# A fused two-layer attention and expert kernel: packed loads, bias rows on TensorE, queries in two cuts, earlier turns of the output, a float32r gather

## The diff under test

- The 16 early loads become 5 on the SyncE queue and one short one on the ScalarE queue: x with the mask, the context with the key weights, the query weights with both gate weights, the value weights, and the context by heads. All biases and gains come as one row on one partition.
- That row is spread over the tokens by a product with a tile that is 1 in partition 0 and 0 elsewhere (`spread`), which also starts the sum of the key and query projections and of the last router's logits. The value bias is added to x instead, by GpSimd.
- Queries are split and turned in two cuts, 4 heads and 12 heads, where it was 8 and 8. The first scores wait for 4 heads, and the turns of the other groups lie between scores.
- The turned outputs of the first three groups of heads are taken in the last steps of the attention loop, and the moments of the layernorm behind attention are taken for each part of the columns as it is added.
- Ahead of the experts the tokens are only centred on VectorE; the factor 1/std goes into the two float32r parts of the tokens and into the scale of the exponential.
- The gather multiplies one-hots in float32r with high and low parts of the tokens, four experts and then four, where it was two and then six in float32.
- The last scatter goes to banks of its own by token tile, and the earlier ones are added to x ahead of it.
- Some copies and memsets change their engine.

The core of the diff:

```diff
+FIRST = 4
...
+TURN_O = (18, 19, 21)
+TURN_Q = (1, 3, 5)
+WARM_START, WARM, WARM_ROUND = 9, 3, 3
...
-TWO_HALVES = (slice(0, NH // 2), slice(NH // 2, NH))
+FIRST_REST = (slice(0, GH), slice(GH, NH))
...
+        xn2_p, onehot = [sb(f"xn2_{p}", [P, TT, D], F32R) for p in ("hi", "lo")], sb("onehot", [P, TT, NE, CAP], F32R)
...
+        def high(eng, layer, what, src, nat, places, heads):
+
+            eng.tensor_copy(part(nat, places[0], heads), src[:, heads]).then_inc(A[layer][what + "_h"], 1)
...
+        def rest_of(eng, layer, what, src, rest, nat, places, cut, heads):
+
+            eng.wait_ge(A[layer][what + "_h"], cut + 1)
+            eng.tensor_tensor(rest[:, heads], src[:, heads], part(nat, places[0], heads), ALU.subtract).then_inc(A[layer][what + "_r"], 1)
...
+        def middle_low(eng, chain, layer, what, rest, nat, places, cut, heads):
+
+            _, _, mid, _, lo = places
+            eng.wait_ge(A[layer][what + "_r"], cut + 1)
+            chain.then(eng.tensor_copy(part(nat, mid, heads), rest[:, heads]))
+            eng.tensor_tensor(part(nat, lo, heads), rest[:, heads], part(nat, mid, heads), ALU.subtract).then_inc(A[layer][what + "_lo"], 1)
...
                 ORDER.append(("A", n // GH, n % GH))
-                if 0 < n < LAG:
-                    ORDER.append(("W", 0, 0))
+                if n in TURN_Q:
+                    ORDER.append(("Q", 1 + TURN_Q.index(n), 0))
+                elif n < LAG:
+                    ORDER.append(("W", n, 0))
...
+                if n in TURN_O:
+                    ORDER.append(("O", TURN_O.index(n), 0))
...
-        ORDER += [("O", 0, 0), ("O", 1, 0), ("V", NG - 1, 0), ("O", 2, 0), ("O", 3, 0)]
+        ORDER += [("V", NG - 1, 0), ("O", 3, 0)]
...
-            sp.dma_start(ctxT_s[:], ctxT).then_inc(loaded["ctxT"], 16)
-            sp.dma_start(wk_s[:], wk).then_inc(loaded["wk"], 16)
-            sp.dma_start(xs[:], x).then_inc(loaded["x"], 16)
-            sp.dma_start(bk_s[:], bk.partition_broadcast(P)).then_inc(loaded["bk"], 16)
-            sp.dma_start(wq_s[:], wq).then_inc(loaded["wq"], 16)
-            sp.dma_start(maski[:], mask).then_inc(loaded["mask"], 16)
-            for dst, src in ((graw[:, 0:2], g_xattn), (graw[:, 2:4], g_ffn)):
-                sp.dma_start(dst, src.partition_broadcast(P)).then_inc(loaded["gains"], 16)
-            for dst, src in ((bq_s, bq), (bv_s, bv)):
-                sp.dma_start(dst[:], src.partition_broadcast(P)).then_inc(loaded["bias"], 16)
+            sp.dma_start(xm_s[:], xm).then_inc(loaded["xm"], 16)
+            sp.dma_start(ck_s[:], ck).then_inc(loaded["ck"], 16)
+            sp.dma_start(wqg_s[:], wqg).then_inc(loaded["wqg"], 16)
             sp.dma_start(wv_s[:], wv).then_inc(loaded["wv"], 16)
-            sp.dma_start(gw0[:], gate0).then_inc(loaded["gate0"], 16)
             sp.dma_start(ctx_s[:], ctx).then_inc(loaded["ctx"], 16)
-            sp.dma_start(gw1[:], wg1).then_inc(loaded["gate1"], 16)
...
+            act.dma_start(vecs[0:1, :], vectors).then_inc(loaded["vecs"], 16)
+            act.wait_ge(tg_ps, 1)
+            act.activation(tg[:], bank(SPREAD)[:, 0:4], ACT.Tanh).then_inc(tg_ready, 1)
...
+            q_hi = part(q_nat, Q_PLACES[0], ALL_HEADS[0])
+            copies(0, "q", q_hi, rq, q_nat, Q_PLACES, FIRST_REST[:1])
+            copies(0, "q", q_hi, rq, q_nat, Q_PLACES, FIRST_REST[1:], 1)
+            take_k(0, TURN[2], 2)
+            take_q(0, 1)
+            take_k(0, TURN[3], 3)
+            take_q(0, 2)
             act.wait_ge(tg_ready, 1)
...
+            act.wait_ge(rs_ok[1], 1)
+            for t in range(TT):
+                act.activation(xn2_p[HI][:, t, :], xn2[:, t, :], ACT.Copy, scale=rs[1][:, 1, t:t + 1]).then_inc(xn2_hi, 1)
...
+            for t in range(TT):
+                act.activation(lg[:, t, :], lg[:, t, :], ACT.Exp, scale=rs[1][:, 1, t:t + 1]).then_inc(ex_ok, 1)
...
+            def first_queries(layer, src):
+
+                high(dve, layer, "q", src, q_nat, Q_PLACES, FIRST_REST[0])
+                rest_of(dve, layer, "q", src, rq, q_nat, Q_PLACES, 0, FIRST_REST[0])
+                middle_low(dve, chain, layer, "q", rq, q_nat, Q_PLACES, 0, FIRST_REST[0])
+                high(dve, layer, "q", src, q_nat, Q_PLACES, FIRST_REST[1])
+                take_q(layer, 0)
+                rest_of(dve, layer, "q", src, rq, q_nat, Q_PLACES, 1, FIRST_REST[1])
...
+                        if g == 0 and h == 0:
+                            middle_low(dve, chain, layer, "q", rq, q_nat, Q_PLACES, 1, FIRST_REST[1])
+                        if g == 0 and h == 1:
+                            take_k(layer, 1)
...
+                stats = 2 * layer + 1
+                take_o(0)
+                take_o(1)
                 add_output(*OUT_PARTS[0])
-                take_o(NG - 1)
-                for g0, n in OUT_PARTS[1:]:
-                    add_output(g0, n)
-                dve.wait_ge(a["x_ok"], len(OUT_PARTS))
+                take_o(2)
+                columns(stats, 0)
+                add_output(*OUT_PARTS[1])
+                take_o(3)
+                columns(stats, 1)
+                add_output(*OUT_PARTS[2])
...
+            high(dve, 0, "k", projected(KEYS_PS), k_nat, K_PLACES, ALL_HEADS[0])
+            rest_of(dve, 0, "k", projected(KEYS_PS), rk, k_nat, K_PLACES, 0, ALL_HEADS[0])
+            middle_low(dve, chain, 0, "k", rk, k_nat, K_PLACES, 0, ALL_HEADS[0])
+            dve.wait_ge(q_ps, 1)
+            first_queries(0, projected(QUERIES_PS))
...
-            moments(1)
-            norm(1, lambda t: xn2[:, t, :])
+            for t in range(TT):
+                dve.wait_ge(mv_ok[1], t + 1)
+                dve.tensor_scalar(xn2[:, t, :], xs[:, t, :], mv[1][:, t, 0:1], None, ALU.subtract).then_inc(xn_ok[1], 1)
...
-            for e0, e1_ in ((0, 2), (2, NE)):
+            for e0, e1_ in ((0, FIRST), (FIRST, NE)):
...
-            dve.wait_ge(down_ps, CHUNKS)
-            dve.wait_ge(scat_ps, NPAIR - 2)
-            dve.tensor_copy(y_s[:, (NPAIR - 1) % 2, :], bank(DOWN)[:, 0:D]).then_inc(y_ok, 1)
-            dve.wait_ge(scat_ps, NPAIR)
+            dve.wait_ge(scat_ps, NPAIR - 1)
             dve.tensor_tensor(xs[:], xs[:], bank(SCATTER).rearrange("p (t d) -> p t d", t=TT), ALU.add).then_inc(x2_ok, 1)
             dve.wait_ge(x2_ok, 1)
-
-
-            moments(2)
+            dve.wait_ge(down_ps, CHUNKS)
+            dve.tensor_copy(y_s[:, (NPAIR - 1) % 2, :], bank(DOWN)[:, 0:D]).then_inc(y_ok, 1)
+            got = []
+            for t in range(TT):
+                dve.wait_ge(scat_ps, NPAIR + t)
+                dve.tensor_tensor(xs[:, t, :], xs[:, t, :], bank(HT[t])[:, 0:D], ALU.add).then_inc(x2_ok, 1)
+                dve.wait_ge(x2_ok, t + 2)
+                got.append(chain.add(dve.bn_stats(st[2][:, t, 0, :], xs[:, t, :])))
+            for t in range(TT):
...
+                    elif what == "Q":
+                        turn_q(layer, g)
...
+            def spread(dst, first, n, start=True):
+
+                return pe.matmul(dst, ones_row[:], vecs[:, first:first + n], start=start, stop=not start, skip_group_check=True)
...
+            def project(b, src, w, t):
+
                 for d in range(DT):
-                    last = pe.matmul(bank(SCORE_K[t])[:, first:first + D], ctxT_s[:, d, t * P:(t + 1) * P], w[:, d, :],
-                                     start=(d == 0), stop=(d == DT - 1))
-                last.then_inc(ready, 1)
-
...
+            spread_tokens(KEYS_PS, D)
...
-                        last = pe.matmul(bank(GATHER[d])[:, e0 * CAP:e1_ * CAP], xn2[:, t, d * P:(d + 1) * P],
-                                         onehot[:, t, e0:e1_, :].rearrange("p e s -> p (e s)"), start=(t == 0), stop=(t == TT - 1))
+                        for p in (HI, LO):
+                            last = pe.matmul(bank(GATHER[d])[:, e0 * CAP:e1_ * CAP], xn2_p[p][:, t, d * P:(d + 1) * P],
+                                             onehot[:, t, e0:e1_, :].rearrange("p e s -> p (e s)"), start=(t == 0 and p == HI),
+                                             stop=(t == TT - 1 and p == LO))
...
+                if pair == NPAIR - 1:
+                    for t in range(TT):
+                        pe.matmul(bank(HT[t])[:, 0:D], gated_t[:, t, pair, :], y_s[:, pair % 2, :], start=True, stop=True).then_inc(scat_ps, 1)
+                    return
```

More of the change, by code:

```diff
@@ L132, in build_program @@
         xn3, xn3T = xn, xnT
-        st = [sb(f"st{i}", [P, TT, 6]) for i in range(4)]
+        st = [sb(f"st{i}", [P, TT, (1, len(OUT_PARTS))[i % 2], 6]) for i in range(4)]
         mv = [sb(f"mv{i}", [P, TT, 2]) for i in range(4)]
@@ L162, in build_program @@
         n_hot = TT * NE * CAP
[L163 removed]
+        gated = place[0][:, 0:n_hot].rearrange("p (t e s) -> p t e s", t=TT, e=NE)
         h_s = place[1][:, 0:2 * HALF].rearrange("p (a b) -> p a b", a=2)
@@ L359, in _ @@
                 ready()
-            for v in v_aug:
```

(94 more changed lines are left out.)

313 lines of the change are left out of this document (166 added, 147 removed).

## The computation

```python
x = x + tanh(g_xattn[0]) * L0_xattn(layernorm(x), ctx, ctx, mask, Wq, bq, Wk, bk, Wv, bv)  # 16 heads of 16
x = x + tanh(g_ffn[0])   * L0_ffn(layernorm(x), gate_w, w_gate, w_up, w_down)   # 8 experts, each takes its top 64 tokens
x = x + tanh(g_xattn[1]) * L1_xattn(layernorm(x), ctx, ctx)                     # causal, 16 heads, no weights
x = x + tanh(g_ffn[1])   * L1_ffn(layernorm(x), ws_in, ws_out, w1, w2, w_gate, gate_bias)  # shared MLP + top 2 of 8
# L0_ffn: affinity = softmax(x @ gate_w.T); gating, idx = top_k(affinity.T, 64)
#         h = silu(x[idx] @ w_gate[e].T) * (x[idx] @ w_up[e].T); out[idx] += gating * (h @ w_down[e].T)
```

## Where the time went without the edit

| what | before |
|---|---|
| median of 3 runs | 178.66 us |
| profiled execution, its own time | 179.65 us |
| profiled execution, span of the slowest core (core 0) | 177.9 us |
| spans of the 8 cores | 173.6 to 177.9 us |
| TensorE matmul busy | 157.9 us (89% of the span) |
| VectorE busy | 87.1 us (49%) |
| ScalarE busy | 64.5 us (36%) |
| chain that ended last, TensorE / VectorE / DMA | 67% / 20% / 4% |

### One profiled run, no edit

How to read it: one execution, slowest core, us unless ns; L and a number is a source line. 1 busy time by engine, 2 the same in 40 slices (tenths; PEclk the granted TensorE clock), 3 DMA queues, 4 the chain that set the end, 5 groups by cost and what they waited for, 6 DMA issues and landing times.

```text
span 177.9 us, 2886 instructions; the slowest of 8 cores (173.6 to 177.9 us)
## 1 busy us (share of the span) xinstructions
PE 157.9 (89%) x1126; PEld 94.1 (53%) x1127; DVE 87.1 (49%) x243; ACT 64.5 (36%) x110; POOL 36.5 (21%) x63
## 2 busy tenths in 40 slices
PE   7449969998759899999999999987999988899993
PEld 1338727645256335344444444551667773399882
DVE  0285998845549821202102102106798748355864
ACT  2045815676057002410220220399825451344000
POOL 7471770000200040000000000001499910100000
PEclk9988987999997999999999999999999999999999
DMA  5768999999860003999999999940000000000000
GB/s 134 163 157 332 337 311 348 354 306 344 263 232 9 0 0 125 295 289 330 328 357 317 350 328 372 321 194 0 2 2 4 0 4 0 0 0 0 4 29 29
DMA packets 5341, 31.01 MB, mean 174 GB/s; under 512 B 1360, under 2 KB 2000, under 8 KB 3152
## 3 DMA queue, kind: packets, MB, share of 16 engines
q1 hardware_dynamic: 5328, 30.83, 53.5%
HBM read 30.56 MB, written 0.26 MB: 173 GB/s over the span
## 4 chain that ended last, share of the span: by engine, by line
PE 67%; DVE 20%; DMA 4%; ACT 3%; issue 3%; POOL 1%; SPq 1%; POOLq 0%; DVEq 0%; ACTq 0%
PE ps L1021 15%; PE ps L1100 10%; PE ps L1045 8%; DMA bk_s<-in_bk 4%; PE ps L861 4%; PE ps L879 4%; PE ps L863 3%; PE ps L1032 3%; PE ps L1052 2%; PE ps L780 2%; PE ps L998 2%; PE ps L824 2%; DVE top L680 2%; PE ps L929 2%; PE ps L827 2%
## 5 line engine op out<-in xcount | busy, mean ns | idle before, releaser
L1021 PE MATMUL ps<-gu_s,k_t 128*64 128x512 f32 x128 | 30.5, 600 | 0.3 <-issue 0.3
L780 PE MATMUL ps<-zerosb 128*128 128x512 bf16 x87 | 25.8, 408 | 4.1 <-DVE zerosb L627 1.0
L456 ACT ACTIVATE probs<-ps 128x512 f32<-128x512 f32 (+1 forms) x32 | 17.2, 544 | 19.8 <-PE ps L865 10.0
L705 DVE TENSOR_TENSOR probs<-probs,ps 128x512 f32<-128x512 f32 x8 | 5.5, 689 | 34.2 <-PE ps L1021 32.7
L339 POOL TENSOR_SCALAR rs<-mv 128x2 f32<-128x2 f32 x4 | 0.8, 191 | 88.5 <-DVE mv L544 88.5
L861 PE MATMUL ps<-q_t,k_t 99*128 99x256 bf16 (+1 forms) x64 | 16.4, 270 | 0.8 <-DVE mT L592 0.7
L494 ACT ACTIVATE probs<-ps 128x512 f32<-128x512 f32 x8 | 4.8, 598 | 32.0 <-PE ps L1021 32.0
L780 PEld LDWEIGHTS ps<-zerosb 128*128 128x128 bf16 x87 | 7.8, 103 | 16.0 <-POOL rs L340 2.2
L863 PE MATMUL ps<-mT,head_row 128*128 128x256 bf16 x64 | 15.6, 267 | 0.0
L1045 PE MATMUL ps<-wd_s,probs 128*64 128x256 f32 x128 | 15.2, 381 | 0.0
L1021 PEld LDWEIGHTS ps<-gu_s,k_t 128*64 128x64 f32 x128 | 8.3, 136 | 12.4 <-issue 11.7
(11 more groups left out here) (210 smaller groups left out, 285.0 us busy)
## 6 DMA issues: line engine op xcount, KB each, us to landing
gu_s<-in_gate_up SPq DMA_DIRECT2D x8, 2048.0 KB, 17.3
wd_s<-in_down SPq DMA_DIRECT2D x8, 1024.0 KB, 17.9
w_s<-in_w SPq DMA_DIRECT2D x1, 2048.0 KB, 12.9
wsi_s<-in_ws_in SPq DMA_DIRECT2D x1, 512.0 KB, 9.2
w_s<-in_w1s SPq DMA_DIRECT2D x1, 512.0 KB, 9.9
ctxT_s<-in_ctxT SPq DMA_DIRECT2D x1, 256.0 KB, 3.1
wk_s<-in_wk SPq DMA_DIRECT2D x1, 256.0 KB, 3.9
xs<-in_x SPq DMA_DIRECT2D x1, 256.0 KB, 5.9
```

Source lines behind the costliest of these rows:

```text
L456: act.activation(probs[g % 2][:, h, 0:width], bank(SCORE_K[h % 2])[:, 0:width], ACT.Exp, scale=SCALE).then_inc(a["p_ok"], 1)
L780: pe.matmul(bank(b).rearrange("p (a b) -> p a b", a=4), zerosb[:], bcast(zerosb[:], 1, 4), start=True, stop=True, skip_group_check=True)
L1021: last = pe.matmul(bank(banks[j % 2])[64 * e:64 * e + 64, :], xin[:, d, 2 * pair + e, :], gu_s[j % GU_SLOTS][:, w, e, d, :], start=(d == 0 ...
```

## Measured

The kernel now needs 2.1% more time.

The changed kernel takes 182.34 us (median of 4 runs, 181.75 to 183.28), the kernel before 178.72 us beside it: a ratio of 1.021, with a 95% interval of 1.016 to 1.026. It is slower by about 3.6 us, clear of noise, though the interval doesn't settle whether by more than 2%; 8 us less were forecast.

What follows compares the result with a forecast made beforehand. Only steps on the chain of waits around the unchanged expert products were taken to pay. Their gains summed to 9.6 us, of which 8.2 were kept for collisions within attention: 170.5 us, range 166.5 to 174.8 us.

Steps and rivals of the forecast that it cites:

- the one about the queries: Layer 0's start: first scores 4.5 us sooner, 1.5 us given back to the other 12 heads' split and turns; 3 us net.
- its other side: First attention: TensorE's clock drops in new gaps, ScalarE and VectorE delay exponentials; at most 2 us left, 176.5 us; no separate chance.
- The start: Ahead of layer 0's scores: x some 3 us sooner, query projection begins about 2 us sooner and runs about 1 us less.
- Layer 1's queries: Ahead of layer 1's attention: waiting for one turned group instead of two, and a shorter split, gains 1 us.
- The gather: Ahead of the expert products: one-pass products of two parts take half, less a longer first one-hot; gains 1.5 us.
- The split of 4 heads in place of all: Layer 0's first scores: waiting for the split of 4 heads instead of 16 gains 1.5 us.
- Behind the first attention: Standard deviation leaves the chain, moments are half hidden, turned outputs come earlier; gains 2 us.
- The last scatter and the sum behind it: Behind the experts: the last scatter, 1.15 us, is split and overlapped, as is the sum; gains 0.8 us.
- The end of layer 1's attention: Behind layer 1's attention: its end gives 1.3 us.

## Looking back

### Why the prediction was wrong

The forecast was 170.5 us; the time is 182.3 us, and the sign was wrong.

**The main cause.** The step that failed is the one about the queries: that splitting 4 heads first, with the rest of the start, would bring the first scores 4.5 us forward, and that only 1.5 us of this would go back to the 12 other heads' splits and turns between the first maxima. On a typical core the first scores did come nearly 4 us sooner (the median over the cores of one execution is 16.5 us after, 20.3 us before), but the scores for the exponential, which the rest waits for, came at 25.3 us in place of 25.4: 3.7 us went back, not 1.5. From first scores to these took 7.9 to 9.6 us instead of 4.4 to 5.9. The turns between the scores wait for VectorE's copies in TensorE's fixed order (1.85 us at the second group), ScalarE waits behind them (2.10 us) and then carries copies up to the scores for the exponential. With the queries back in two cuts of 8 heads and all turns ahead of the scores, the kernel took 179.09 us instead of 182.34: 3.25 of the 3.6 us lost. The stages of the slowest cores account for it: 2.1 us less from the query projection to the scores for the exponential in layer 0 (12.76 for 14.88 us), and in layer 1 1.7 us less up to its first exponential, of which 0.5 us went back behind it. That kernel also had one copy of keys back on VectorE and two more products of zeros in each attention loop; what these alone do wasn't measured. An order that lets the first scores start early isn't worth its gain if the work taken out lies ahead of the next step that all wait for.

**TensorE's clock.** The waits in the loop cost twice. On core 0 of the changed kernel TensorE was busy for 1.15 of the 3 us from 17 us on, and from 19.0 us it had a granted clock of 0.50, the 1.2 GHz level, for 6.8 us; from the query projection to the scores for the exponential it took 15.5 us, where the two cores with the clock at 1.00 took 13.84. It fell on six of the eight cores in this loop, against two before the change; with all turns ahead of the scores no core's clock left 1.00 in it, and the stretch took 12.75 us on all of them. So the order costs about 1.1 us by itself and the clock up to 1.7 us more. The prediction had named the clock in its other side, at 176.5 us, and taken it for unlikely. The Trainium skill, "TensorE: Matmul & The Clock Gate", in its section on HAM oscillation, tells of loops whose waits bring the array back to the half clock again and again. The rows of core 0 agree in part: the clock fell to 0.50 within a wait of the loop, but once only.

**The start.** Two steps of the forecast concern it: the query projection was to begin about 2 us sooner, as x lands sooner, and to run about 1 us shorter, at a full clock. The second came true: its eight products took 1.98 us on all eight cores, where seven of the eight took 3.2 to 3.8 us before. The first didn't. x did land 3.3 us sooner, but the projection began only 0.7 us sooner by the median of the cores (10.5 for 11.2 us), and later than before on the two slowest. The biases come as a row of its own, whose products began at 5.1 to 7.3 us, and TensorE had nothing to do from about 5 us until then. On the two cores where it came last the eight key products took 3.35 and 3.76 us where the others took 1.97, the queries began at 13.1 and 14.2 us where the others began at 9.8 to 10.7, and these two cores set the time. On the first of them the granted clock was 0.51 from 8 to 11 us; on the other only the doubled length of the products, from the first one on, tells of the low clock. With the cut undone this start alone held back four cores: 15 products of zeros at the start in place of 9 brought 179.09 to 176.47 us, 1.3% under the kernel before, and the key products took 1.97 us on every core. So the product that adds the bias isn't what held the slowest core (leaving out those of keys and queries gave 176.48 us); the low clock behind the idle time ahead of it is. The landing of the row doesn't decide alone: with the cut undone and 9 products of zeros, one core had it at 6.29 us and key products of 3.76 us, and another at 6.60 us and 1.97.

**Layer 1's queries**, expected to gain 1 us from waiting for fewer heads, lost 1.75 from last scatter to first exponential (15.29 for 13.54 us). The first scores were 1.4 us sooner, but those for the exponential began at 132.05 us on the slowest core of both kernels, and ScalarE then took four copies of weights, from 132.69 us on, and began the first exponential at 134.34 us. These copies cost only together with the cut of the queries: moved ahead of the queries, with the cut left in, they gave 1.6 us up to the first exponential on a core with an undisturbed clock, 0.5 us of this went back in the next stage, and the kernel's time fell by 0.25 us, within its scatter; with the query cut undone they stayed in place and lay in ScalarE's idle time.

**What was right.** The gather: 1.5 us expected, 3.86 to 2.37 us measured. In float32r with two parts of the tokens half of the experts took 1.15 us, where six of eight took 2.78 in float32. Most of this shows in the experts' stage, 54.14 for 55.71 us. The split of 4 heads in place of all brought the first scores 1.35 us nearer to the query projection (5.92 us behind its start, 7.27 before on the core with a full clock), as the 1.5 us of the forecast say; it was given back behind them.

**What was mis-sized.** Even with the queries' cut undone and the start covered, the kernel is only 2.3 us under the kernel before, where 8.2 us were forecast, so the other terms were too large as well. Behind the first attention 2 us were expected from the standard deviation, the moments and the turned outputs; the stage from the first scores for the exponential to the router's logits gained 0.65 us by the median of the cores (1.27 us on the slowest, where half is the low clock of that core before), and the next one gave 0.3 us back. The last scatter and the sum behind it were to give 0.8 us; with the queries as before, the stage from scatter to first exponential took 13.55 us, no less than before the change (13.54). The end of layer 1's attention was to give 1.3 us, and the stage from its first exponential to the last feed-forward products grew by 0.5 us, by 1.0 us with the cut undone. Which of the turned outputs, the moments by parts of the columns and the router's bias products did that, wasn't tried.

### What to carry to other kernels

Measure an early start at the next step on which every engine waits, not at its own first instruction: here nearly 4 us at the first scores were 0.1 us at the first scores for the exponential. A transpose put between products holds back all that stands behind it in TensorE's order, so its inputs must be ready there by the order of the other engines too; check this on VectorE's and ScalarE's streams before it is moved. With many cores and one time, look at the slowest core's start: the latest landing of a load on any core, and what TensorE does until then, decided more here than the median (two cores stood 2.5 us above the rest).

### What the runs showed that was not expected

- A row of 3 KB issued from ScalarE's queue at 1.84 us was waited for until 6.77 us on one core and 7.26 us on another; in the chain of waits this transfer stands with 4.80 us. The Trainium skill, "DMA: Bandwidth & Descriptors", in its specifications, gives about 0.6 us to the first byte on this path. The 4.80 us here are to the landing, with the large loads already in flight, and no row parts the first byte from the rest.
- The same program has cores that differ by more than 5 us, 174.6 to 180.0 us: the row of biases landed at different times, and TensorE's clock was low in different places. With the queries' cut undone and 15 products of zeros at the start they lie between 172.4 and 174.9 us.
- Products of zeros are an unsteady cover: the 15 at the start took 6.27 us on one core and 4.90 us on another of the same execution.
